# Two-layer transformer on one core: where GpSimd's wide additions, a layer's moments and the form of its norm stand in the second layer

## The chip, the core and the metric

The kernel runs on one core of one Trainium2 chip. The metric is the device time of one launch, in microseconds (us). A core has TensorE (PE, with its weight loads shown as PEld), VectorE (DVE), ScalarE (ACT), GpSimd (POOL) and SyncE (SP); each runs its own instruction stream in order and they meet in semaphores. The arrays in on-chip memory (SBUF) have 128 partitions; matmul results land in PSUM.

## The reference

The input is x of 32 sequences of 256 tokens of 128 features, so 8192 tokens. Each of two layers adds to x an attention branch and a feed-forward branch, both fed by the layer norm of x:

```python
x = L0_attn_x
xn = _layernorm(x, axis=-1)
x = x + _L0_attn_ref(xn, ...) + _L0_ffn_ref(xn, ...)
xn = _layernorm(x, axis=-1)
x = x + _L1_attn_ref(xn, ...) + _L1_ffn_ref(xn, ...)
```

Only the second layer matters here. Its attention uses positive random features: for each head of 8 columns, `comb = dn @ projection.T - norm_sq`, then `exp(comb - max(comb)) / sqrt(64) + 1e-6` for the queries and the keys, then products with the values and a normalisation. Its feed-forward branch goes twice (`C = 2`) through a router that takes the best 2 of 6 experts, six experts and two shared ones (each up, `silu(gate) * h`, down), a residual and an RMS norm:

```python
y = residual + z
y = y * jax.lax.rsqrt(jnp.mean(y * y, axis=-1, keepdims=True) + EPS) * norm_w[j]
```

## The kernel before, in words

The first layer is done by other blocks; its routed experts leave their rows in device memory (`slots_out`). `second_block` does the second layer. It cuts the 8192 tokens into 16 groups of 512 tokens (4 tiles of 128). A group needs two passes of the feed-forward branch, its cycles 0 and 1, and in each cycle half of its attention. A pass is called a run: 32 runs, in the order (side 0, cycle 0), (side 1, cycle 0), (side 0, cycle 1), (side 1, cycle 1), which are runs j = 0, 1, 2, 3 of one iteration. `over_runs` writes, for each engine, a loop of 7 iterations of four runs, with the last iteration written out behind it. A run has eight slots, k = 0 to 7, one for each of the two shared and six routed experts. Each engine has a function `slot(k, prev, run, nxt, far)` that says what it issues in a slot: work of the run itself, tail work of the run before (`prev`, slots 0 to 4), and preparation of the run behind (`nxt`) and of the one after that (`far`). The loop turns between slots 4 and 5 of a run j = 0. So the order on every engine is fixed in the code, and nothing is scheduled at run time.

What VectorE does in a slot: `silu` (L1641, then L1647 for a shared expert, or L1651 and L1656 for a routed one); in slots 0, 1, 2 and 4 a `feature`, which is a maximum over PSUM (L1676, adds to the semaphore `f_own`) and the subtraction of it (L1678); in slot 7 the router of `nxt` (L1620 to L1628); in slot 0 the attention's denominators (L1708); in slot 3 the RMS norm of `prev` (L1668). For a new group, so where `nxt` has cycle 0 (run is j = 3 or j = 0), it also does `moments` in slot 1 (L1728, L1732) and `norm` in slot 3 (L1737).

What GpSimd does: it fetches the routed rows of a new group by indirect DMA into `yr` (`fetch`, L1467, slots 5 and 6, two runs ahead), multiplies them by their weight (L1475) and adds them to x (L1479), both written in slot 0 of the run before the group's first; it gives the inverse deviation in slot 2 (L1443, L1445) and the inverse root mean square (L1506, L1508); it splits the turned input of `nxt` into a rounded and a rest part in slot 5 (`halve`: L1451 and L1453); it makes `res` = x plus the projection's bias in slot 7 of a cycle-0 run (L1517); and it adds the finished feed-forward to `res` in slot 4 behind a cycle-1 run (L1512), after which SyncE stores the group. L1475, L1479, L1512, L1517, L1451 and L1453 are the wide ones, over 128 x 512 elements. All of them start as soon as their operands are there and GpSimd has reached them.

TensorE does the matmuls of gate, up and down (L134 to L136, L2009), of the features (L1923, L1934) and the turns (L1901, L1977). ScalarE evaluates tanh, exp and the copies out of PSUM.

Of the kernel before, what the change touches and what calls it, by code (L numbers as in the profile page):

```python
# [25 lines left out]
P = 128  # L26
# [3 lines left out]
GROUP = 4  # L30
# [1225 lines left out]
def second_block(nc, core, out_dram, slots_out, wide_dram, kq_dram):  # L1256
# [14 lines left out]
    with ExitStack() as ctx:  # L1271
# [151 lines left out]
        def _(pool):  # L1423
# [46 lines left out]
            def add_rows(r):  # L1470

                rows = bass.ds(r.group * GROUP, GROUP)
                pool.wait_ge(y_in, 64 * r.group + 64)
                carry_wait(core, pool)
                pool.tensor_tensor(yr[:, :, :], yr[:, :, :], core.weight[:, rows].unsqueeze(2).broadcast_to([P, GROUP, P]),  # L1475
                                   ALU.mult).then_inc(share_ready, 1)
                pool.wait_ge(share_ready, r.group + 1 + BASE)
                carry_wait(core, pool)
                pool.tensor_tensor(core.x[:, rows, :], core.x[:, rows, :], yr[:, :, :], ALU.add).then_inc(x_ready, 1)  # L1479

            def head(r):
                place_of(r)
                fetch(r, range(GROUP))
                add_rows(r)
                inverse_std(r)
                halve(r)
                place_of(Run(0, 1))
                fetch(Run(0, 1), range(GROUP))

            def slot(k, prev, run, nxt, far):  # L1490
# [6 lines left out]
                if nxt and nxt.cyc == 0 and k == 0:  # L1497
                    add_rows(nxt)
# [10 lines left out]
                if k == 4 and prev and prev.cyc == 1:  # L1509
                    pool.wait_ge(cur_ready, 4 * prev.b + 4 + BASE)  # L1510
                    pool.wait_ge(read[OUT], prev.b + 1 + BASE)
                    pool.tensor_tensor(res[:, prev.side], res[:, prev.side], cur[:, prev.side, CYCLES],  # L1512
                                       ALU.add).then_inc(fin_done, 1)
                if k == 7 and run.cyc == 0:
                    pool.wait_ge(written, 16 * run.group - 16 + BASE)
                    carry_wait(core, pool)
                    pool.tensor_tensor(res[:, run.side], core.x[:, bass.ds(run.group * GROUP, GROUP), :],  # L1517
                                       field(core, "pb").unsqueeze(1).broadcast_to([P, GROUP, P]),
                                       ALU.add).then_inc(res_ready, 1)
# [62 lines left out]
        def _(dve):  # L1582
# [165 lines left out]
            def slot(k, prev, run, nxt, far):  # L1748
# [15 lines left out]
                if nxt and nxt.cyc == 0:  # L1764
                    if k == 1:
# [435 lines left out]
```

## Time and profile before

| what | value |
|---|---|
| median of 3 timed runs | 2208.49 us (2202.17 to 2211.93) |
| the profiled execution's own time | 2197.03 us |
| its span in the trace | 2194.9 us |
| PE busy | 1817.9 us, 83% |
| DVE busy | 1797.9 us, 82% |
| ACT busy | 1138.9 us, 52% |
| POOL busy | 592.0 us, 27% |

The page's slices (40 of 55 us each, a digit is the tenth of the slice that the engine was busy) read for DVE `6675888888888873438998988989989989989997`. The second layer is the part from about 970 us on, the last 22 or so slices. There DVE stands at 8 and 9 throughout. Instructions are named by their line (L1737) and by the program's names: `s_cur<-x,s_mv,s_rstd` writes `s_cur` and reads `x`, `s_mv`, `s_rstd`. Busy time means that an instruction was in execution; it does not say that it advanced all that time.

### The profile page before, as it was taken

Reading aid. Unit: us, or ns where it says so; the run is one execution under the profiler, and the core shown is the slowest. Engines: PE = TensorE matmul, PEld = TensorE weight load, DVE = VectorE, ACT = ScalarE, POOL = GpSimd, SP = SyncE. Lnnn points to the kernel's source line nnn. Section 1 sums busy time; section 2 is a strip of 40 time slices with the busy share of each in tenths; the row PEclk is TensorE's granted clock in tenths of the full one; section 3 lists DMA queues with packets and bytes.
Section 4 is the critical chain, followed back from the end, with each engine's and each line's share of the span. In section 5 each row is a group of like instructions: output and inputs, shape, how many; then the busy total and the mean of one; then the engine's idle time right before and its main releaser. Section 6 shows DMA issues by size and latency. Waiting matters only on the chain.

```text
span 2194.9 us, 45538 instructions
## 1 busy us (share of the span) xinstructions
PE 1817.9 (83%) x12976; PEld 1351.3 (62%) x12976; DVE 1797.9 (82%) x3794; ACT 1138.9 (52%) x1822; POOL 592.0 (27%) x835
## 2 busy tenths in 40 slices
PE   7123999999999995958988879889889889798897
PEld 7111555555566554746766767667667667676675
DVE  6675888888888873438998988989989989989997
ACT  3000555555555552416655656656556556556565
POOL 3002344444444441031221230321312211302210
PEclk9985999999999997979999999999999999999999
DMA  6002333333333313622322322232323223232322
GB/s 247 14 0 66 106 106 105 102 99 103 101 107 103 108 47 105 185 68 82 95 78 83 88 74 87 85 96 76 99 74 97 78 69 91 80 91 78 102 78 68
DMA packets 162675, 198.58 MB, mean 90 GB/s; under 512 B 18704, under 2 KB 105712, under 8 KB 162272
## 3 DMA queue, kind: packets, MB, share of 16 engines
q1 hardware_dynamic: 158368, 188.17, 28.7%
q0 software_dynamic: 4160, 8.53, 1.4%
q8 instruction: 83, 1.36, 0.3%
q14 instruction: 64, 0.52, 0.1%
HBM read 125.15 MB, written 54.53 MB: 82 GB/s over the span
## 4 chain that ended last, share of the span: by engine, by line
DVE 25%; PE 18%; issue 9%; ACT 2%; DVEq 1%; DMA 1%; POOL 1%; SPq 0%; POOLq 0%; ACTq 0%
DVE s_gh L1641 6%; PE s_ps_d L2009 6%; DVE s_gh L1651 4%; DVE s_fmax L1676 3%; DVE s_h L1656 2%; PE s_ps_c L1923 1%; DVE s_cur L1737 1%; PE s_ps_u L134 1%; PE s_ps_u L136 1%; PE s_ps_u L135 1%; DVE s_cur L1668 1%; DVE s_above L1622 1%; PE s_ps_n L1955 1%; PE s_ps_c L1914 1%; ACT s_h L1793 1%
## 5 line engine op out<-in xcount | busy, mean ns | idle before, releaser
L813 DVE TENSOR_REDUCE a_mx<-a_ps_a 128x2 f32<-128x512 f32 x512 | 328.2, 681 | 73.5 <-PE a_ps_a L975 69.7
L909 ACT ACTIVATE a_ex<-a_ps_s 128x1024 f32<-128x1024 f32 x256 | 261.8, 1023 | 184.8 <-PE a_ps_s L996 181.8
L2009 PEld LDWEIGHTS s_ps_d<-pack,s_h 128*128 128x128 f32 x2048 | 266.0, 198 | 100.8 <-DVE s_h L1656 54.0
L2009 PE MATMUL s_ps_d<-pack,s_h 128*128 128x128 f32 x2048 | 295.9, 289 | 33.7 <-DVE s_h L1656 17.8
L1793 ACT ACTIVATE s_h<-s_ps_u,s_half_ub 128x512 f32<-128x512 f32 x256 | 176.2, 688 | 206.5 <-PE s_ps_u L136 206.5
L1798 ACT ACTIVATE s_th<-s_ps_g,s_half_b 128x512 f32<-128x512 f32 x256 | 174.3, 681 | 121.7 <-PE s_ps_g L136 73.1
L975 PE MATMUL a_ps_a<-a_kz,a_qs 128*128 128x512 f32 x512 | 186.9, 430 | 23.0 <-DMA a_kz<-a_ks 12.6
L1641 DVE SCALAR_TENSOR_TENSOR s_gh<-s_ps_g,s_gate_b,s_h 128x512 f32<-128x512 f32 x256 | 190.4, 744 | 13.1 <-issue 11.7
L996 PE MATMUL a_ps_s<-a_qm,a_kz 128*128 128x256 f32 x1024 | 191.1, 308 | 0.0
L134 PE MATMUL s_ps_g<-s_x_hi,s_gate_hi 128*128 128x512 f32 x256 | 124.3, 486 | 52.9 <-DVE s_gh L1641 30.8
L1011 PE MATMUL a_ps_o<-a_ex,a_vs 128*32 128x256 f32 x2048 | 163.6, 391 | 3.5 <-ACT a_ex L909 1.3
L1676 DVE TENSOR_REDUCE s_fmax<-s_ps_c 128x16 f32<-128x1024 f32 x128 | 155.3, 1213 | 6.4 <-PE s_ps_c L1923 6.3
L1678 DVE TENSOR_TENSOR s_feat<-s_ps_c,s_fmax 128x1024 f32<-128x1024 f32 x128 | 156.7, 1224 | 4.4
L996 PEld LDWEIGHTS a_ps_s<-a_qm,a_kz 128*128 128x128 f32 x1024 | 142.4, 189 | 18.7 <-issue 15.7
L1656 DVE TENSOR_TENSOR s_h<-s_gh,s_wide_w 128x512 f32<-128x512 f32 x192 | 132.9, 692 | 17.1 <-DVE s_gh L1651 12.7
L1804 ACT ACTIVATE s_feat<-s_feat 128x1024 f32<-128x1024 f32 x128 | 134.6, 1051 | 17.0 <-DVE s_feat L1678 17.0
L1506 POOL TENSOR_SCALAR s_msq<-s_msq 128x4 f32<-128x4 f32 x32 | 6.2, 194 | 505.8 <-ACT s_sq L1870 505.8
L1651 DVE SCALAR_TENSOR_TENSOR s_gh<-s_th,s_gh 128x512 f32<-128x512 f32 x192 | 136.8, 712 | 6.6
L134 PE MATMUL s_ps_u<-s_x_hi,s_up_hi 128*128 128x512 f32 x256 | 127.2, 497 | 0.0
L1923 PE MATMUL s_ps_c<-s_stack_p,s_rows 128*128 128x256 f32 x512 | 95.1, 309 | 37.9 <-DVE s_feat L1678 30.0
L975 PEld LDWEIGHTS a_ps_a<-a_kz,a_qs 128*128 128x128 f32 x512 | 89.4, 192 | 56.4 <-ACT a_full L903 19.0
L1923 PEld LDWEIGHTS s_ps_c<-s_stack_p,s_rows 128*128 128x128 f32 x512 | 70.2, 193 | 57.1 <-DVE s_feat L1678 45.5
(325 smaller groups left out, 3902.9 us busy)
## 6 DMA issues: line engine op xcount, KB each, us to landing
s_wide_w<-wide_dram SPq DMA_DIRECT2D x192, 256.0 KB, 3.4
s_rows<-kq_dram SPq DMA_DIRECT2D x96, 256.0 KB, 4.1
stack<-a_halves SPq DMA_DIRECT2D x64, 256.0 KB, 2.0
a_kz<-a_ks SPq DMA_DIRECT2D x256, 64.0 KB, 2.1
a_ks<-stack SPq DMA_DIRECT2D x96, 128.0 KB, 2.7
a_qs<-stack SPq DMA_DIRECT2D x96, 128.0 KB, 2.6
kq_dram<-s_kq_hi SPq DMA_DIRECT2D x32, 256.0 KB, 3.4
kq_dram<-s_kq_lo SPq DMA_DIRECT2D x32, 256.0 KB, 3.5
```

The lines of the kernel that those rows point to most:

```text
L134: pe.matmul(out, lh, rh, start=start, stop=False)
L813: dve.tensor_reduce(mx[:, r.par, t, 4 * g + 2 * jp:4 * g + 2 * jp + 2], ps_a[place % 2][:, :].rearrange("p (h k) -> p h k", h=2), AX.X, AL ...
L909: act.activation(ex[:, u % 2], ps_s[u % 2][:, :].rearrange("p (j q) -> p j q", j=4), ACT.Exp).then_inc(exped, 1)
L975: pe.matmul(ps[:, :], qs[:, r.par, g, t * P:(t + 1) * P], kz[:, r.par, g, 2 * jp:2 * jp + 2, :], start=True, stop=True).then_inc(rows_made, 1)
L996: last = pe.matmul(ps_s[u % 2][:, j * SEQ:(j + 1) * SEQ], kz[:, b.par, g, j, kt * P:(kt + 1) * P], qm[:, g, :], start=True, stop=True)
L1641: dve.scalar_tensor_tensor(gh[:, x % 2], ps_g[x % 2][:, :], gate_b[:, x:x + 1], h[:, x % 2], ALU.add, ALU.mult).then_inc(gh_ready, 1)
L1651: dve.scalar_tensor_tensor(gh[:, x % 2], th[:, x % 2], 1.0, gh[:, x % 2], ALU.add, ALU.mult).then_inc(full_ready, 1)
L1656: dve.tensor_tensor(h2[:, x % 2], gh[:, x % 2], wide_w[:, e % WIDE, :], ALU.mult).then_inc(h2_ready, 1)
L1676: dve.tensor_reduce(fmax[:, i % 2, :], ps, AX.X, ALU.max).then_inc(f_own, 1)
L1793: act.activation(h[:, x % 2], ps_u[:, :], ACT.Identity, bias=half_ub[:, x:x + 1], scale=0.5).then_inc(h_ready, 1)
L1923: last = pe.matmul(ps_c[:, 4 * M * g:4 * M * g + 4 * M], rows[:, g, kq, tiles(t)], stack_p[:, :], start=True, stop=True)
L2009: last = pe.matmul(ps_d[:, tiles(t)], h2[:, x % 2, tiles(t)], step(x)[4], start=x == 0 and t == 0, stop=x == STEPS - 1 and t == GROUP - 1, ...
```

## The change

Four edits in `second_block`:

1. GpSimd's wide additions get one more wait, `beside_feature(run, i)`: they start only once VectorE has finished the maximum of feature i of the run. `add_rows` is split: the multiplication (`share_rows`) stays in slot 0 and waits for the maximum of feature 0; the addition moves to slot 1 and waits for that of feature 1.
2. `res` = x + bias moves from slot 7 of a cycle-0 run to slot 1 of the next run, and waits for the maximum of feature 1. The addition that finishes a group stays in slot 4 and waits for the maximum of feature 3 (only where there is a following run).
3. `moments` moves from slot 1 to slot 2 on VectorE.
4. `norm` is a `scalar_tensor_tensor` whose second tensor is the inverse deviation, broadcast along the row, and no longer a `tensor_scalar` with two per-partition scalars.

```diff
+            def beside_feature(run, i):
+
+                pool.wait_ge(f_own, 4 * run.b + i + 1 + BASE)
+                carry_wait(core, pool)
+
+            def share_rows(r, run=None):
+
                 pool.wait_ge(y_in, 64 * r.group + 64)
                 carry_wait(core, pool)
-                pool.tensor_tensor(yr[:, :, :], yr[:, :, :], core.weight[:, rows].unsqueeze(2).broadcast_to([P, GROUP, P]),
+                if run:
+                    beside_feature(run, 0)
+                pool.tensor_tensor(yr[:, :, :], yr[:, :, :], core.weight[:, bass.ds(r.group * GROUP, GROUP)].unsqueeze(2).broadcast_to([P, GROUP, P]),
                                    ALU.mult).then_inc(share_ready, 1)
+
+            def add_rows(r, run=None):
+
+                rows_of = bass.ds(r.group * GROUP, GROUP)
                 pool.wait_ge(share_ready, r.group + 1 + BASE)
                 carry_wait(core, pool)
-                pool.tensor_tensor(core.x[:, rows, :], core.x[:, rows, :], yr[:, :, :], ALU.add).then_inc(x_ready, 1)
+                if run:
+                    beside_feature(run, 1)
+                pool.tensor_tensor(core.x[:, rows_of, :], core.x[:, rows_of, :], yr[:, :, :], ALU.add).then_inc(x_ready, 1)
...
                 if nxt and nxt.cyc == 0 and k == 0:
-                    add_rows(nxt)
+                    share_rows(nxt, run)
+                if nxt and nxt.cyc == 0 and k == 1:
+                    add_rows(nxt, run)
+                if k == 1 and prev and prev.cyc == 0:
+                    pool.wait_ge(written, 16 * prev.group - 16 + BASE)
+                    carry_wait(core, pool)
+                    beside_feature(run, 1)
+                    pool.tensor_tensor(res[:, prev.side], core.x[:, bass.ds(prev.group * GROUP, GROUP), :],
+                                       field(core, "pb").unsqueeze(1).broadcast_to([P, GROUP, P]),
+                                       ALU.add).then_inc(res_ready, 1)
...
                 if k == 4 and prev and prev.cyc == 1:
                     pool.wait_ge(cur_ready, 4 * prev.b + 4 + BASE)
                     pool.wait_ge(read[OUT], prev.b + 1 + BASE)
+                    if run:
+                        beside_feature(run, 3)
                     pool.tensor_tensor(res[:, prev.side], res[:, prev.side], cur[:, prev.side, CYCLES],
                                        ALU.add).then_inc(fin_done, 1)
-                if k == 7 and run.cyc == 0:
...
-                    dve.tensor_scalar(cur[:, r.side, 0, t, :], core.x[:, r.group * GROUP + t, :], mv[:, t, 0:1],
-                                      rstd[:, t:t + 1], ALU.subtract, ALU.mult).then_inc(xn_ready, 1)
+                    dve.scalar_tensor_tensor(cur[:, r.side, 0, t, :], core.x[:, r.group * GROUP + t, :], mv[:, t, 0:1],
+                                             rstd[:, t:t + 1].broadcast_to([P, P]), ALU.subtract, ALU.mult).then_inc(xn_ready, 1)
...
                 if nxt and nxt.cyc == 0:
-                    if k == 1:
+                    if k == 2:
                         moments(nxt)
```

The added lines shift the numbers: L1475 becomes L1481, L1479 L1491, L1517 L1518, L1506 L1528, L1508 L1530, L1512 L1536, and VectorE's lines stand 18 higher (L1676 is L1694, L1737 is L1755).

GpSimd in the loop, before, from the finishing addition in a run j = 3 to the multiplication of the new group's rows; ISA and REGISTER_ALU rows compute a wait's number or an address:

```order
L1512 TENSOR_TENSOR s_res<-s_res,s_cur 128x512 [waits s_read_OUT,s_cur_ready]
L1460 ISA [waits s_x_ready]
L1460 COPY s_place<-slot 128x4
L1461 REGISTER_ALU
L1467 DMA s_yr<-slots_out,s_place 128x128 [waits s_place_ready]
L1467 DMA s_yr<-slots_out,s_place 128x128
L1449 ISA
L1451 CAST s_x_hi<-s_curt 128x512 [waits s_read_TURN]
L1453 TENSOR_TENSOR s_x_lo<-s_curt,s_x_hi 128x512 [waits s_hi_ready]
L1467 DMA s_yr<-slots_out,s_place 128x128 x2
L1473 ISA
L1475 REGISTER_ALU [waits s_y_in]
```

The same stretch now:

```order
L1472 REGISTER_ALU [waits s_read_OUT,s_cur_ready]
L1536 TENSOR_TENSOR s_res<-s_res,s_cur 128x512 [waits s_f_own]
L1460 ISA [waits s_x_ready]
L1460 COPY s_place<-slot 128x4
L1461 REGISTER_ALU
L1467 DMA s_yr<-slots_out,s_place 128x128 [waits s_place_ready]
L1467 DMA s_yr<-slots_out,s_place 128x128
L1449 ISA
L1451 CAST s_x_hi<-s_curt 128x512 [waits s_read_TURN]
L1453 TENSOR_TENSOR s_x_lo<-s_curt,s_x_hi 128x512 [waits s_hi_ready]
L1467 DMA s_yr<-slots_out,s_place 128x128 x2
L1477 ISA
```

Nothing changes place here, but the first addition now waits for `s_f_own`, and the fetches and the two instructions of `halve` stand behind it in the same queue.

VectorE around slots 1 and 2 of a run j = 3, before, from the last of the statistics in slot 1:

```order
L1728 BN_STATS s_stats<-x 128x6
L1729 REGISTER_ALU
L1732 BN_AGGR s_mv<-s_stats 128x2 x4
L1675 REGISTER_ALU
L1676 TENSOR_REDUCE s_fmax<-s_ps_c 128x16
L1677 REGISTER_ALU
L1678 TENSOR_TENSOR s_feat<-s_ps_c,s_fmax 128x1024
L1639 REGISTER_ALU
L1641 SCALAR_TENSOR_TENSOR s_gh<-s_ps_g,s_gate_b,s_h 128x512
L1646 REGISTER_ALU
L1647 SCALAR_TENSOR_TENSOR s_h<-s_th,s_gh 128x512
```

and now, to the first of the statistics:

```order
L1693 REGISTER_ALU
L1694 TENSOR_REDUCE s_fmax<-s_ps_c 128x16
L1695 REGISTER_ALU
L1696 TENSOR_TENSOR s_feat<-s_ps_c,s_fmax 128x1024
L1657 REGISTER_ALU
L1659 SCALAR_TENSOR_TENSOR s_gh<-s_ps_g,s_gate_b,s_h 128x512
L1664 REGISTER_ALU
L1665 SCALAR_TENSOR_TENSOR s_h<-s_th,s_gh 128x512
L1743 ISA
L1746 ISA
L1746 BN_STATS s_stats<-x 128x6
```

The statistics (BN_STATS, BN_AGGR) move behind feature 1 and the expert work of slot 2; the features, the subtraction and the expert instructions keep their order.

## Rows read from the trace of the kernel before

**Rows 1.** Busy time by engine (windows), 1180 to 2150 us; columns: window, length, busy, PEclk, DMA

```profile
1180.00:2150.00 970.00, 856.53 (x6136) 683.98 (x6135) 891.07 (x1653) 592.67 (x1040) 210.09 (x237) 0.98 0.29 85
```

**Rows 2.** Timeline of DVE: the denominators, one row a run; start, length

```profile
1484.65 0.24 DVE L1708 TENSOR_SCALAR s_den<-s_ps_m 128x16 f32<-128x16 f32 x2
...
1518.29 0.25 DVE L1708 TENSOR_SCALAR s_den<-s_ps_m 128x16 f32<-128x16 f32 x2
...
1553.85 0.25 DVE L1708 TENSOR_SCALAR s_den<-s_ps_m 128x16 f32<-128x16 f32 x2
...
1593.86 0.26 DVE L1708 TENSOR_SCALAR s_den<-s_ps_m 128x16 f32<-128x16 f32 x2 [1.39 <-PE s_ps_m L1977]
```

**Rows 3.** Groups by line, DVE, whole span; count, busy us, mean ns, idle before

```profile
L1651 DVE SCALAR_TENSOR_TENSOR s_gh<-s_th,s_gh 128x512 f32<-128x512 f32 x192 | 136.8, 712 | 6.6
...
L1668 DVE SCALAR_TENSOR_TENSOR s_cur<-s_acc,s_rms,pack 128x128 f32<-128x128 f32 x128 | 36.3, 344 | 2.0 <-POOL s_rms L1508 2.0
...
L1737 DVE TENSOR_SCALAR s_cur<-x,s_mv,s_rstd 128x128 f32 (+1 forms) x64 | 31.2, 548 | 1.6 <-POOL s_rstd L1445 1.6
...
L1622 DVE TENSOR_TENSOR s_above<-s_gb 128x144 f32<-128x144 f32 x32 | 24.2, 758 | 0.0
...
L1620 DVE TENSOR_TENSOR s_gb<-s_g,pack 128x24 f32<-128x24 f32 x32 | 15.0, 470 | 1.1
```

**Rows 4.** One line's instructions, whole span: count, ns minimum/median/maximum, first and last start

```profile
L1620 DVE TENSOR_TENSOR s_gb<-s_g,pack x32: 182/184/993, 983.3 to 2143.9; 128x24 f32<-128x24 f32 x32
L1622 DVE TENSOR_TENSOR s_above<-s_gb x32: 299/301/1439, 983.8 to 2144.3; 128x144 f32<-128x144 f32 x32
L1651 DVE SCALAR_TENSOR_TENSOR s_gh<-s_th,s_gh x192: 691/692/1383, 1005.2 to 2180.2; 128x512 f32<-128x512 f32 x192
L1678 DVE TENSOR_TENSOR s_feat<-s_ps_c,s_fmax x128: 1223/1224/1226, 994.5 to 2170.0; 128x1024 f32<-128x1024 f32 x128
L1641 DVE SCALAR_TENSOR_TENSOR s_gh<-s_ps_g,s_gate_b,s_h x256: 734/743/753, 995.6 to 2179.4; 128x512 f32<-128x512 f32 x128
```

**Rows 5.** Timeline of POOL and DVE, a router in slot 7; in brackets, idle before

```profile
1545.92 1.29 POOL L1479 TENSOR_TENSOR x<-x,s_yr 128x512 f32 x1 [0.27 <-POOL s_yr L1475]
...
1545.95 1.43 DVE L1622 TENSOR_TENSOR s_above<-s_gb 128x144 f32<-128x144 f32 x1
```

**Rows 6.** Timeline of DVE: a norm beside nothing, then slots 3 to 6, run j = 3

```profile
975.50 1.11 DVE L1737 TENSOR_SCALAR s_cur<-x,s_mv,s_rstd 128x128 f32<-128x128 f32 x4 [1.61 <-POOL s_rstd L1445]
...
1570.59 2.07 DVE L1737 TENSOR_SCALAR s_cur<-x,s_mv,s_rstd 128x128 f32 x4
...
1575.94 1.22 DVE L1678 TENSOR_TENSOR s_feat<-s_ps_c,s_fmax 128x1024 f32<-128x1024 f32 x1
...
1582.38 0.69 DVE L1656 TENSOR_TENSOR s_h<-s_gh,s_wide_w 128x512 f32<-128x512 f32 x1 [0.19 <-DVE s_gh L1651]
```

**Rows 7.** Timeline of POOL over the same slots

```profile
1570.76 1.31 POOL L1512 TENSOR_TENSOR s_res<-s_res,s_cur 128x512 f32<-128x512 f32 x1 [3.45 <-DVE s_cur L1668]
...
1576.31 1.28 POOL L1453 TENSOR_TENSOR s_x_lo<-s_curt,s_x_hi 128x512 fp32r<-128x512 f32 x1
...
1583.04 1.04 POOL L1475 TENSOR_TENSOR s_yr<-s_yr,weight 128x512 f32<-128x512 f32 x1 [2.94 <-DMA s_yr<-slots_out,s_place]
```

**Rows 8.** Timeline of DVE and POOL where GpSimd comes second

```profile
1310.51 0.69 DVE L1656 TENSOR_TENSOR s_h<-s_gh,s_wide_w 128x512 f32<-128x512 f32 x1
...
1310.61 1.06 POOL L1451 CAST s_x_hi<-s_curt 128x512 fp32r<-128x512 f32 x1 [2.11 <-ACT s_curt L1821]
```

**Rows 9.** Waits of DVE, whole span: us in total, times, longest

```profile
DVE s_v L1692 <- PE s_ps_m L1939: 17.1, 7, 3.6
...
DVE s_den L1708 <- PE s_ps_m L1977: 10.0, 8, 1.4
```

**Rows 10.** Busy time by engine around a late denominator

```profile
1584.00:1588.00 4.00, 2.73 (x28) 1.66 (x26) 3.76 (x10) 2.57 (x5) 1.37 (x2) 1.00 0.73 179
...
1592.00:1596.00 4.00, 4.00 (x24) 3.51 (x23) 2.54 (x7) 1.37 (x2) 0.00 (x0) 0.80 0.00 0
```

More of the change, by code:

```diff
@@ L1468, in fetch @@
                                             bass.IndirectOffsetOnAxis(place[:, r.side, t:t + 1], 0)).then_inc(y_in, 16)
-            def add_rows(r):
-                rows = bass.ds(r.group * GROUP, GROUP)
+            def beside_feature(run, i):
+                pool.wait_ge(f_own, 4 * run.b + i + 1 + BASE)
+                carry_wait(core, pool)
+            def share_rows(r, run=None):
                 pool.wait_ge(y_in, 64 * r.group + 64)
                 carry_wait(core, pool)
-                pool.tensor_tensor(yr[:, :, :], yr[:, :, :], core.weight[:, rows].unsqueeze(2).broadcast_to([P, GROUP, P]),
+                if run:
+                    beside_feature(run, 0)
+                pool.tensor_tensor(yr[:, :, :], yr[:, :, :], core.weight[:, bass.ds(r.group * GROUP, GROUP)].unsqueeze(2).broadcast_to([P, GROUP, P]),
                                    ALU.mult).then_inc(share_ready, 1)
+            def add_rows(r, run=None):
+                rows_of = bass.ds(r.group * GROUP, GROUP)
                 pool.wait_ge(share_ready, r.group + 1 + BASE)
                 carry_wait(core, pool)
-                pool.tensor_tensor(core.x[:, rows, :], core.x[:, rows, :], yr[:, :, :], ALU.add).then_inc(x_ready, 1)
+                if run:
+                    beside_feature(run, 1)
+                pool.tensor_tensor(core.x[:, rows_of, :], core.x[:, rows_of, :], yr[:, :, :], ALU.add).then_inc(x_ready, 1)
             def head(r):
@@ L1483, in head @@
                 fetch(r, range(GROUP))
+                share_rows(r)
                 add_rows(r)
@@ L1511, in slot @@
                     pool.wait_ge(read[OUT], prev.b + 1 + BASE)
+                    if run:
+                        beside_feature(run, 3)
                     pool.tensor_tensor(res[:, prev.side], res[:, prev.side], cur[:, prev.side, CYCLES],
                                        ALU.add).then_inc(fin_done, 1)
-                if k == 7 and run.cyc == 0:
[L1515 to L1519, printed above, removed]
             over_runs(pool, head, slot)
```

## The prediction

> **What bounds the kernel now.** I read the busy time by windows first, then the groups by line, then the spread of single lines, and last the timelines of VectorE and GpSimd side by side. In the second layer VectorE is busy 891.07 of 970 us, 92%, against 88% for TensorE and 22% for GpSimd [rows 1]. That busy time is not all work. The group L1622 has a mean of 758 ns and L1620 one of 470 [rows 3], while their medians are 301 and 184 and their longest 1439 and 993 [rows 4]: most executions are short and a part is stretched. The timeline shows by what. GpSimd's addition L1479 starts at 1545.92 and lasts 1.29 us; VectorE's L1622, issued at 1545.95, lasts 1.43 [rows 5] and so ends only after it. Both read two operands in SBUF. The norm's four instructions take 1.11 us where GpSimd is quiet and 2.07 where its L1512 starts 0.17 us after the first of them [rows 6, 7]. The reverse is there too: L1451 starts 0.10 us behind VectorE's L1656 and takes 1.06 us [rows 8]. So whoever comes second waits. Where VectorE reads PSUM and one SBUF operand it does not: L1678 stays within 1223 to 1226 ns in 128 executions and L1641 within 734 to 753 in 256 [rows 4], though GpSimd's two-operand L1453 lay from 1576.31 to 1577.59 beside an L1678 that started at 1575.94 and the L1641 behind it [rows 6, 7].
>
> Does a stretched VectorE instruction cost time? The denominators L1708 mark one point of each run [rows 2]. From 1484.65 to 1518.29 is 33.64 us, a run without a router stall; from 1518.29 to 1553.85, the next, with the two router instructions stretched, 35.56. The difference, 1.92 us, is the stretch: 1.43 - 0.30 = 1.13 on L1622 [rows 4, 5], and the rest, about 0.8, on L1620. It passes through in full.
>
> **What the change removes.** The wide additions get a place in which VectorE works from PSUM. Behind a maximum come L1678 and L1641, 1.22 + 0.74 us [rows 4], about 1.9 with the overlap of their ends, before anything reads two SBUF tensors. An addition of 1.31 us [rows 7] fits if it starts within 0.6 us; L1479 starts 0.27 us behind the multiplication that it waits for [rows 5], which I take as the price of a wait with its counter. The terms:
>
> - L1620: 32 x (470 - 184) ns = 9.2 us [rows 3, 4].
> - L1622: 32 x (758 - 301) ns = 14.6 us [rows 3, 4].
> - The norm: 14 of the 16 groups are handled inside the stretch where L1512 goes beside it, each losing 2.07 - 1.11 = 0.96 us [rows 6]: 13.4 us.
> - L1651, stretched by L1517 in slot 5: 192 x (712 - 692) ns = 3.8 us [rows 3, 4].
>
> Together 41.0 us.
>
> **What it may give besides.** Behind two router stalls TensorE has run short of work (2.73 us busy of 4 at 1584), then its granted clock stands at 0.80 over 1592 to 1596 [rows 10], a mixture of 1.2 and 2.4 GHz, and VectorE waits 1.39 us for the denominators at 1593.86 [rows 2]. Such waits sum to 10.0 us in 8 places [rows 9]. Bounds: 0, if the clock falls all the same, and 10.0. TensorE runs short because VectorE stalls, and the cause goes, so I take 7.
>
> **What it adds.** The queue behind the moved additions is the point. In slot 5 of run j = 3, `halve` stands behind L1512 and two fetches. Before, L1453 starts 1576.31 - 1570.76 = 5.55 us after L1512 [rows 7]. Now L1512 starts about 0.2 us after the maximum, which ends as L1678 starts at 1575.94 [rows 6], so near 1576.1, and L1453 near 1581.7. There VectorE has the L1651 and L1656 of slot 6, the latter at 1582.38 [rows 6]; both read two SBUF operands. L1453 holds them up by anything from 0 to its own 1.28 us [rows 7]; it reaches the gap between the two, so I take 0.9. Seven such runs have a `nxt`: 6.3 us. In run j = 0 `halve` is as late, but the loop turns there and VectorE waits for TensorE's values anyway, 17.1 us in 7 places [rows 9]; I take nothing, bounds 0 and 7 x 1.28 = 9.0.
>
> The multiplication in slot 0 must have its rows. Its start was 12.28 us after L1512's (1583.04 against 1570.76 [rows 7]); now the rows are there near 1588.4. Feature 0 follows the denominators at 1593.86 [rows 2], or some 3 to 4 us earlier once the stalls are gone: 2 to 5 us to spare, and the wait costs nothing. `moments` in slot 2 reads x one feature's subtraction and two expert instructions behind the start of L1479, 1.22 + 0.74 + 0.69 = 2.7 us after the maximum against about 1.6 for the addition to end: hidden. The move itself is the same work in another slot. The inverse deviation then ends beside feature 2, and norm in slot 3 has it in time. SyncE's store waits for L1512, and the next work in its queue waits for keys that are made only after feature 3's subtraction: hidden, and about 2 us late if not. `res` made in slot 1 is read in slot 3: hidden, by the whole of slot 2.
>
> The norm's new form: L1668 has it (one per-partition scalar, two SBUF tensors, 128 elements) with a mean of 344 ns [rows 3]. The old one, freed of its stalls, has (64 x 548 - 14 x 960) / 64 = 338. 64 x 6 ns = 0.4 us lost. The ends are 0 and the 4.3 us of the next paragraph's arithmetic, which needs only the slope of rows: (692 - 184) / (512 - 24) = 1.04 ns an element [rows 4], so half of 128 elements is 67 ns, times 64.
>
> The Trainium skill (VectorE: DVE Perf Modes, "Mode 2×_2P — use both read ports for one tensor") says that an fp32 `tensor_scalar` from SBUF to SBUF can go at two elements a cycle, and a form with a second tensor cannot. That speaks against this edit: by it the new norm would take 67 ns longer, 4.3 us in all, and the sum would be 37.4 where it is 41.3. The trace does not show the halved rate in the old form, whose 338 ns stand beside 344.
>
> **The sum.** 41.0 + 7 - 6.3 - 0.4 = 41.3 us. Against the profiled execution's own 2197.0 us (span 2194.9) that is 2155.7. The median shown is 2208.5, 11.5 above that execution; the timed runs spread over 10 us, and nothing in the change touches what made them longer. I forecast from the median: 2208.5 - 41.3 = 2167 us.
>
> **The rivals.**
>
> *A. The late `halve` eats more.* If L1453 costs its full 1.28 us in both kinds of window and the clock falls as before: 41.0 - 14 x 1.28 - 0.4 = 22.7, so 2186 us. For it: exclusive waiting both ways [rows 8], and two-operand work in more than half of a slot. Against: the loop's idle time covers j = 0.
>
> *B. More comes back.* If TensorE's shorter idle also keeps its clock at the loop's turn, half of the 17.1 us of waits for values [rows 9] goes, with all 10.0 of the others: 41.0 + 10 + 8.5 - 6.3 - 0.4 = 53, so 2156 us. Against: that wait has a longer member of 3.6 us, which looks like more than a clock.
>
> *C. The change does not do what it says.* If GpSimd needs 1 us or more between the maximum and its start, each of the 28 additions L1479 and L1512 ends some 0.4 us or more past L1641 and stretches the next two-operand instruction. At 1.5 us that is 28 x 0.9 = 25, with A's 18 there is no gain: 41.0 - 25 - 18 = -2, so 2210 us. Against: the 0.27 us [rows 5].
>
> *D. Slower.* The rows of a new group come so late behind L1512 that the multiplication, the addition and then `moments` in slot 2 hold VectorE. Price: 1 us for each us of lateness, in the 7 runs j = 3. From the landing near 1588.4, multiplication and addition need 2.6 us, and `moments` stands some 8 us behind the denominators, so at about 1598 to 1602; it starts to cost when the rows are 7 us later than now, and decides when they are over 14 us later (7 x 7.5 = 53 us, the 41 and 0.5% of 2208): 2220 us. Against: the fetches' wait is 2.94 us [rows 7].
>
> **How the numbers follow.** The forecast has 0.57, with its own range of 2158 to 2176; A (and what lies between it and the forecast) 0.20; B 0.12; C 0.08, of which a good half is within 0.5%; D 0.03. The range from 2149 to 2192 holds the forecast, A and B with the 5 us that medians of such runs scatter. A measurement of this kernel can tell about 0.5%, 11 us, from no change. Faster by more than that: 0.57 + 0.20 + 0.12 + 0.02 = 0.91; within it 0.06; slower 0.03.
>
> **What would show it.** In the profile of the changed kernel the means of L1638 and L1640 (the router's, before L1620 and L1622) should stand at their medians near 184 and 301, and four norm instructions (L1755) should take 1.1 us. The longest of L1674 or L1669 (before L1656 and L1651) should reach 1.3 to 2 us in runs j = 3, beside L1453. L1696 and L1659 should keep 1226 and 753 ns; if they don't, the place was wrong. The waits of the denominators for TensorE should be under 3 us in total, with the granted clock at 1.00 there. The time between two denominators of runs without a group's preparation should stay at 33.3 and that of the run with a router stall fall from 35.6 to 33.7. The prediction is wrong if VectorE gets idle time in place of its stalls, above all ahead of the maxima of feature 1, which have lost the cover of `moments`.

## The result, and the profile after

| | before | after |
|---|---|---|
| median | 2205.33 us (2199.51 to 2211.93, 6 runs) | 2156.43 us (2148.12 to 2157.65, 6 runs) |
| the profiled execution's own time | 2197.03 us | 2148.12 us |
| its span | 2194.9 us | 2146.3 us |
| PE, DVE busy | 1817.9, 1797.9 us | 1808.2, 1765.1 us |

The ratio is 0.9771, 95% interval 0.9745 to 0.9796: some 49 us faster. 2167 us were forecast, 41 us less than the 2208.5 from which the prediction started. What follows compares one profiled execution of each kernel; both lie about 8 us below their kernel's median, and that of the kernel after is the fastest of its six.

One line's instructions over the whole span, of the kernel after (count, ns minimum/median/maximum, first and last start). The first two answer to L1620 and L1622 of [rows 4], the third to L1651, the next two to L1678 and L1641, the last to the norm of [rows 3]:

```profile
L1638 DVE TENSOR_TENSOR s_gb<-s_g,pack x32: 182/184/186, 985.6 to 2095.8; 128x24 f32<-128x24 f32 x32
L1640 DVE TENSOR_TENSOR s_above<-s_gb x32: 301/301/304, 986.1 to 2096.3; 128x144 f32<-128x144 f32 x32
L1669 DVE SCALAR_TENSOR_TENSOR s_gh<-s_th,s_gh x192: 691/692/1809, 1007.4 to 2131.6; 128x512 f32<-128x512 f32 x192
L1696 DVE TENSOR_TENSOR s_feat<-s_ps_c,s_fmax x128: 1224/1225/1226, 996.5 to 2121.4; 128x1024 f32<-128x1024 f32 x128
L1659 DVE SCALAR_TENSOR_TENSOR s_gh<-s_ps_g,s_gate_b,s_h x256: 734/743/752, 997.6 to 2130.9; 128x512 f32<-128x512 f32 x128
L1755 DVE SCALAR_TENSOR_TENSOR s_cur<-x,s_mv,s_rstd x64: 342/346/351, 977.8 to 2018.4; 128x128 f32<-128x128 f32 x64
```

Router and norm have no stretched execution left: 184, 301 and 346 ns are now also near the maxima. The subtraction and the `silu` over PSUM kept 1225 and 743 ns beside the moved additions. Of the lines shown only L1669 has long ones, up to 1809 ns.

Waits of VectorE after, whole span (us in total, times, longest); the denominators, 10.0 us in [rows 9], have no line any more, and the values (`s_v`) fell from 17.1:

```profile
DVE s_kq_lo L1704 <- ACT s_kq_hi L1846: 11.7, 28, 1.7
DVE s_gh L1659 <- issue: 10.4, 5, 2.3
...
DVE s_v L1710 <- PE s_ps_m L1957: 7.8, 4, 3.3
```

The late `halve`, timeline of GpSimd (start, length, in brackets the idle time before) and then of VectorE, a run j = 3 after:

```profile
1692.93 1.31 POOL L1536 TENSOR_TENSOR s_res<-s_res,s_cur 128x512 f32<-128x512 f32 x1 [7.57 <-DVE s_fmax L1694]
...
1695.19 1.17 POOL L1467 DMA_INDIRECT s_yr<-slots_out,s_place  x1 [0.83 <-POOL s_place L1460]
...
1697.62 0.62 POOL L1451 CAST s_x_hi<-s_curt 128x512 fp32r<-128x512 f32 x1
1698.33 1.26 POOL L1453 TENSOR_TENSOR s_x_lo<-s_curt,s_x_hi 128x512 fp32r<-128x512 f32 x1
```

```profile
1692.78 1.23 DVE L1696 TENSOR_TENSOR s_feat<-s_ps_c,s_fmax 128x1024 f32<-128x1024 f32 x1
...
1695.43 0.69 DVE L1674 TENSOR_TENSOR s_h<-s_gh,s_wide_w 128x512 f32<-128x512 f32 x1
...
1697.56 0.74 DVE L1659 SCALAR_TENSOR_TENSOR s_gh<-s_ps_g,s_gate_b,s_h 128x512 f32<-128x512 f32 x1
1698.34 1.80 DVE L1669 SCALAR_TENSOR_TENSOR s_gh<-s_th,s_gh 128x512 f32<-128x512 f32 x1
1700.33 0.69 DVE L1674 TENSOR_TENSOR s_h<-s_gh,s_wide_w 128x512 f32<-128x512 f32 x1 [0.19 <-DVE s_gh L1669]
```

L1536 starts 0.15 us behind the maximum's end (the subtraction L1696 starts there) and is done before two-operand work begins. L1453 starts 5.40 us after it, 0.01 us ahead of L1669, which takes 1.80 us where 0.69 is usual. That happens in all seven runs j = 3.

**Where the 49 us went.** The denominators mark the runs, as in [rows 2]. From the first to the last of the 32: 1155.1 us before (1026.47 to 2181.55), 1105.0 after (1027.98 to 2132.98), so 50.1 us less, and 1.5 us were lost ahead of the first. By kind of run, sums of the distances:

| runs | before, us | after, us | less |
|---|---|---|---|
| 7 of j = 1 | 235.4 | 235.5 | 0 |
| 7 of j = 2 | 250.4 | 235.8 | 14.6 |
| 7 of j = 3 | 279.6 | 262.7 | 16.9 |
| 6 of j = 0 in which the loop turns | 256.2 | 238.8 | 17.5 |
| the last 4 | 133.4 | 132.2 | 1.2 |

By groups of VectorE's instructions, between the same two marks, the router takes 24.8 us less, the norm 13.1, the waits for the denominators 10.0 and those for the values 9.2 less, and L1669 and L1674 together 5.7 more. Together that is 51.4, against the 50.1 between the marks; smaller groups make up the difference.

A run j = 2 holds one stretched router: at 1518.29 of before it lasts 35.56 us, it lasts 1.88 us longer than the same run after, and L1620 and L1622 are 1.91 us longer in it. The runs at the turn gained more than their norm, whose four instructions went from 2.07 to 1.14 us, 6 x 0.93 = 5.6 us. At the turn TensorE waits and then VectorE waits for it. Timeline of TensorE, the first gate matmul behind two turns, before:

```profile
1314.58 0.77 PE L134 MATMUL s_ps_g<-s_x_hi,s_gate_hi 128*128 128x512 f32 x1 [4.31 <-issue]
...
1466.48 0.47 PE L134 MATMUL s_ps_g<-s_x_hi,s_gate_hi 128*128 128x512 f32 x1 [3.06 <-issue]
```

and VectorE's wait for the values there:

```profile
1321.54 0.49 DVE L1692 TENSOR_TENSOR s_v<-s_ps_m,pack 128x128 f32<-128x128 f32 x2 [3.59 <-PE s_ps_m L1939]
...
1472.24 0.49 DVE L1692 TENSOR_TENSOR s_v<-s_ps_m,pack 128x128 f32<-128x128 f32 x2 [1.21 <-PE s_ps_m L1939]
```

Before, three of six turns look like the first of each pair; after, five have issue waits of 2.72 to 3.13 us and 0.47, and one has 0.76:

```profile
1587.32 0.47 PE L134 MATMUL s_ps_g<-s_x_hi,s_gate_hi 128*128 128x512 f32 x1 [2.72 <-issue]
...
1876.47 0.76 PE L134 MATMUL s_ps_g<-s_x_hi,s_gate_hi 128*128 128x512 f32 x1 [3.12 <-issue]
```

0.47 and 0.77 us for the same matmul are the two levels of TensorE's clock: the granted clock reads 1.00 (2.4 GHz) over 1466.50 to 1466.95 and 0.50 (1.2 GHz) over 1314.60 to 1315.30, both before. The first matmul doesn't tell the whole of it. Over the 6 us behind it the clock is (windows; the first two of before, the other three of after):

```profile
1314.58:1320.58 6.00, 6.00 (x44) 4.87 (x46) 2.13 (x3) 1.37 (x2) 0.00 (x0) 0.50 0.21 63
1466.48:1472.48 6.00, 6.00 (x53) 4.85 (x54) 2.63 (x6) 1.76 (x3) 0.82 (x1) 0.72 0.11 31
...
1587.32:1593.32 6.00, 6.00 (x61) 5.03 (x62) 3.32 (x7) 2.58 (x6) 2.65 (x3) 1.00 0.13 30
1731.12:1737.12 6.00, 6.00 (x52) 4.80 (x53) 2.57 (x6) 1.76 (x3) 2.23 (x3) 0.72 0.09 28
1876.47:1882.47 6.00, 6.00 (x42) 4.87 (x46) 2.34 (x4) 1.38 (x2) 2.22 (x3) 0.50 0.07 25
```

In these two traces the time of the run goes with it. Three turns of before and two of after have 0.72 there and last 41.3 to 41.6 and 40.4 to 40.5 us: about 1 us apart, which is the norm. The rest of the 17.5 us is in the other turns. Before has three with an issue wait over 4 us and a clock of 0.50 to 0.56 (43.9 to 44.0 us), after none; after has three at a clock of 1.00 (38.6 to 38.8 us), before none, and one at 0.50 (41.7 us).

### The profile page after: what moved, and what is told of

Same layout as the page of the kernel before. It is cut to its first block, busy times and chain, and to the rows that moved or that the text cites. A ratio compares the mean times of both kernels' runs of the same rounds, so it can differ in the third digit from the quotient of the medians.

```text
span 2146.3 us, 45648 instructions
## 1 busy us (share of the span) xinstructions
PE 1808.2 (84%) x12976; PEld 1339.5 (62%) x12976; DVE 1765.1 (82%) x3794; ACT 1139.4 (53%) x1822; POOL 589.3 (27%) x835
## 4 chain that ended last, share of the span: by engine, by line
PE 23%; DVE 21%; issue 7%; ACT 2%; DVEq 1%; POOL 1%; DMA 1%; ACTq 0%; POOLq 0%; SPq 0%
PE s_ps_d L2027 7%; DVE s_gh L1659 5%; DVE s_gh L1669 4%; DVE s_h L1674 2%; PE s_ps_c L1941 2%; DVE s_fmax L1694 2%; PE s_ps_u L134 2%; PE s_ps_u L136 1%; PE s_ps_u L135 1%; PE s_ps_n L1973 1%; PE s_ps_c L1932 1%; PE s_ps_g L134 1%; PE s_ps_d L2036 1%; DVE s_acc L1679 1%; PE s_ps_g L136 1%
## 5 line engine op out<-in xcount | busy, mean ns | idle before, releaser
L2027 PEld LDWEIGHTS s_ps_d<-pack,s_h 128*128 128x128 f32 x2048 | 259.8, 194 | 107.6 <-DVE s_h L1674 60.2
L2027 PE MATMUL s_ps_d<-pack,s_h 128*128 128x128 f32 x2048 | 288.5, 284 | 39.4 <-DVE s_h L1674 22.8
L1659 DVE SCALAR_TENSOR_TENSOR s_gh<-s_ps_g,s_gate_b,s_h 128x512 f32<-128x512 f32 x256 | 190.6, 744 | 13.9 <-issue 10.4
L1694 DVE TENSOR_REDUCE s_fmax<-s_ps_c 128x16 f32<-128x1024 f32 x128 | 155.4, 1214 | 6.0 <-PE s_ps_c L1941 6.0
L1696 DVE TENSOR_TENSOR s_feat<-s_ps_c,s_fmax 128x1024 f32<-128x1024 f32 x128 | 156.8, 1225 | 4.4
L1674 DVE TENSOR_TENSOR s_h<-s_gh,s_wide_w 128x512 f32<-128x512 f32 x192 | 133.9, 697 | 17.1 <-DVE s_gh L1669 12.7
L1669 DVE SCALAR_TENSOR_TENSOR s_gh<-s_th,s_gh 128x512 f32<-128x512 f32 x192 | 140.6, 733 | 6.6
L1518 POOL TENSOR_TENSOR s_res<-x,pack 128x512 f32<-128x512 f32 x16 | 17.6, 1097 | 335.8 <-DVE s_fmax L1694 335.8
L136 PE MATMUL s_ps_g<-s_x_lo,s_gate_hi 128*128 128x512 f32 x256 | 103.0, 402 | 0.0
```

Of the source, the lines that this page charges most:

```text
L1659: dve.scalar_tensor_tensor(gh[:, x % 2], ps_g[x % 2][:, :], gate_b[:, x:x + 1], h[:, x % 2], ALU.add, ALU.mult).then_inc(gh_ready, 1)
L1669: dve.scalar_tensor_tensor(gh[:, x % 2], th[:, x % 2], 1.0, gh[:, x % 2], ALU.add, ALU.mult).then_inc(full_ready, 1)
L1674: dve.tensor_tensor(h2[:, x % 2], gh[:, x % 2], wide_w[:, e % WIDE, :], ALU.mult).then_inc(h2_ready, 1)
L1694: dve.tensor_reduce(fmax[:, i % 2, :], ps, AX.X, ALU.max).then_inc(f_own, 1)
L2027: last = pe.matmul(ps_d[:, tiles(t)], h2[:, x % 2, tiles(t)], step(x)[4], start=x == 0 and t == 0, stop=x == STEPS - 1 and t == GROUP - 1, ...
```

## The experiments

Ratios are to the kernel before, run beside each on the same chip. Its median was 2203.0 us for rows_only, finish_only, norm_only and halve_gap, 2205.0 for vector_filler, halve_gap_j3, before_flat and after_flat, and 2196.7 for halve_flat and bias_only.

### The rows' two steps and the moments alone (rows_only)

```diff
+            def share_rows(r, run=None):
...
+                if run:
+                    beside_feature(run, 0)
...
+            def add_rows(r, run=None):
...
+                if run:
+                    beside_feature(run, 1)
...
-                    if k == 1:
+                    if k == 2:
                         moments(nxt)
```

> The kernel before with only the new group's multiplication and addition put beside features 0 and 1, and the moments in slot 2 (which that needs). Theory 1 (stalls passed through in full, and TensorE's clock kept by them): the router's stretch of 9.2 + 14.6 + 1 us goes, and with it the 10.0 us of waits for the denominators, so 35 us less than before, near 2170; the waits for the denominators go under 1 us, the granted clock stands at 1.00 there. The norm stays at 2.07 us beside L1512. Rival (the clock falls for a reason of its own): 25 us less, near 2180, and about 10 us of such waits remain. If the wait for the values at the loop's turn also shrinks here, its 9 us belong to this edit and the time is near 2161.

Measured: 2161.86 us, ratio 0.9818 (0.9794 to 0.9842), 40 us less. The router has no stretched execution left (L1635, the L1620 of before, at 182/184/186 ns), and no denominator is waited for; the norm still has a mean of 548 ns. The router's 24.8 us and the denominators' 10.0 explain 35, and the turns did the rest: they last 41.1 to 42.3 us where before three lasted 44, and the waits for the values are 4.0 us less. So the largest part needs neither the finishing addition nor the norm's form. The move of the moments is in this run too and was not tried alone.

### The finishing addition alone (finish_only)

```diff
                     pool.wait_ge(read[OUT], prev.b + 1 + BASE)
+                    if run:
+                        beside_feature(run, 3)
                     pool.tensor_tensor(res[:, prev.side], ...
```

> The kernel before with only the finishing addition held until the maximum of feature 3. Theory 1: the 14 norms fall from 2.07 to 1.11 us (13.4 us), and L1453 behind two fetches stretches L1651 in slot 6 of the seven runs j = 3 by 1.1 us each (7.8 us): 6 us less than before, near 2199, and up to 15 less if the wait for the values at the loop's turn shrinks by the 9 us seen in the changed kernel. Rival (holding the addition moves the stall only): no change within 3 us. A norm still over 1.2 us would speak against both.

Measured: 2187.23 us, ratio 0.9925 (0.9904 to 0.9947), 16 us less. By lines (count, busy, mean ns, idle before), the norm is freed, and L1658, the first of the expert's two instructions over SBUF, is stretched in slot 6:

```profile
L1658 DVE SCALAR_TENSOR_TENSOR s_gh<-s_th,s_gh 128x512 f32<-128x512 f32 x192 | 146.5, 763 | 6.6
L1744 DVE TENSOR_SCALAR s_cur<-x,s_mv,s_rstd 128x128 f32 (+1 forms) x64 | 17.8, 340 | 1.6 <-POOL s_rstd L1445 1.6
```

Seven L1658 take 1.80 us, beside the late L1453. Between the first and the last denominators (1033.37 to 2174.69) it is 1141.3 us, 13.8 less than before. VectorE's busy time there is only 6.0 us less (1057.95 to 1051.92): the norm lost 13.5 us of stretches and the router 12.5 (its means are 306 and 510 ns where there were 470 and 758), but L1658, L1663 and two small instructions of the router took back 20.3. The rest of the gain is waits: the denominators' went from 10.0 to 5.5 us and the values' from 17.1 to 9.2, while the maxima now wait 4.7 us more for TensorE. The six turns last 245.6 us where they lasted 256.2. So this edit alone mostly moves the stalls; only with the rows' steps beside features 0 and 1 do they go.

### The norm's new form alone (norm_only)

```diff
-                    dve.tensor_scalar(cur[:, r.side, 0, t, :], core.x[:, r.group * GROUP + t, :], mv[:, t, 0:1],
-                                      rstd[:, t:t + 1], ALU.subtract, ALU.mult)
+                    dve.scalar_tensor_tensor(cur[:, r.side, 0, t, :], core.x[:, r.group * GROUP + t, :], mv[:, t, 0:1],
+                                             rstd[:, t:t + 1].broadcast_to([P, P]), ALU.subtract, ALU.mult)
```

> The kernel before with only the norm's form changed. Theory 1 (rows): 64 instructions 6 to 10 ns longer, 0.4 to 0.6 us, no change that the time shows; the first two norm instructions beside L1512 stay stretched, as the new form also reads two SBUF operands. Rival (the old form runs at two elements a cycle): 67 ns each, 4.3 us more. Third reading (only the old form was held by GpSimd): 13 us less.

Measured: 2201.58 us, ratio 1.0002 (0.9986 to 1.0019). One line's instructions:

```profile
L1737 DVE SCALAR_TENSOR_TENSOR s_cur<-x,s_mv,s_rstd x64: 337/343/1380, 976.6 to 2074.2; 128x128 f32<-128x128 f32 x64
```

The undisturbed instruction takes 343 ns in this form; 341 is the median of the old one in finish_only. The new form is held up by GpSimd like the old (maximum 1380), with a mean of 565 ns where there were 548. The form is worth nothing by itself, neither way.

### Useless work for VectorE where the stretches were (vector_filler)

The changed kernel with

```diff
+                if k == 7 and nxt and run.j in (2, 3):
+                    for u in range(2):
+                        dve.tensor_tensor(filler[:, u, :], field(core, "up"), field(core, "gw"), ALU.mult)
```

> The changed kernel, and in slot 7 of the runs j = 2 and 3, ahead of the router, two useless VectorE multiplications of 768 elements, about 1.9 us together, as long as the stretch of the router's instructions was before; GpSimd has no part in it. Theory 1 (a stalled VectorE starves TensorE, whose clock then falls, and the denominators come late): 14 x 1.9 = 26 us for the filler, and waits of VectorE for the denominators come back, up to 10 us, with the granted clock under 1 around them: 2183 to 2193. Rival (those waits went with something else in the change, such as GpSimd's traffic): 26 us and no such waits, near 2182.

Measured: 2189.9 us, ratio 0.9937 (0.9916 to 0.9957). 15 pairs of 1.82 us are 27 us and the time rose by some 40 (0.0166 x 2205 = 37, or 41 from span to span). Waits of VectorE, and the place of one of them (window: length, busy by engine, PEclk, DMA):

```profile
DVE s_den L1727 <- PE s_ps_m L1999: 12.4, 10, 1.7
```

```profile
1733.00:1737.00 4.00, 4.00 (x15) 3.38 (x15) 2.58 (x6) 1.06 (x2) 0.00 (x0) 0.50 0.00 0
```

The denominators' waits are back, in 10 of the 15 runs with a filler, with TensorE busy throughout and its granted clock at 0.50, the lower level, in this window (0.50 to 0.73 in the 3 us ahead of the ten). GpSimd's additions are where the change put them. So the wait comes from VectorE falling behind in slot 7, by whatever does it, and the price of a late VectorE is its own microseconds and then, in two cases of three, another 0.6 to 1.7 us of waiting for a TensorE whose clock has fallen.

### The late `halve` put ahead of the fetches (halve_gap, halve_gap_j3)

```diff
+                if k == 5 and nxt and nxt.cyc == 0:
+                    pool.wait_ge(h2_ready, 8 * run.b + 5 + BASE)
+                    carry_wait(core, pool)
+                    halve(nxt)
...
-                if k == 5 and nxt:
+                if k == 5 and nxt and nxt.cyc == 1:
```

The three dots stand for the fetches, which keep their text. In halve_gap_j3 the conditions are `run.j == 3` and `run.j != 3`.

> The changed kernel, with the rounding pair L1451 and L1453 of a cycle-0 nxt held until VectorE has ended the last instruction of slot 5's expert work, and put ahead of the fetches. VectorE then works from PSUM on the values, the keys' rest part and the next gate for about 2.3 us, and the pair needs 2.0 to 2.1. Theory 1: the seven stretched L1669 of 1.80 us return to 0.69 and the time falls by 8 us from the changed kernel, to about 2148. Rival 1 (the pair starts 0.3 us late): L1669 stays stretched by up to 0.4 us in each, 5 us less instead. Rival 2 (the fetches, now 2 us later, hold up the multiplication beside feature 0 or other work): no gain, or slower than the changed kernel.

Measured: 2147.82 us, ratio 0.9757 (0.9731 to 0.9782). By the ratios that is 3 us under the changed kernel, with intervals that overlap, where 8 were expected. The stretch of L1669 (here L1673) is gone (one line's instructions, halve_gap):

```profile
L1673 DVE SCALAR_TENSOR_TENSOR s_gh<-s_th,s_gh x192: 691/692/804, 1006.3 to 2130.0; 128x512 f32<-128x512 f32 x192
```

Runs j = 3 fell from 37.5 to 36.5 us, 7 us in all, but the six turns rose from 238.8 to 246 us, and four of six have a first gate matmul at 0.76 to 0.77. Either the pair's new place at the turn does that (theory A), or the turn varies by itself, by TensorE's issue wait and clock (theory B). The second kernel leaves the pair of the run j = 0 alone:

> As the kernel with the rounding pair in slot 5's gap, but only in runs j = 3; in runs j = 0, where the loop turns, the pair starts as in the changed kernel. In the first form the runs j = 3 took 36.5 us for 37.5, but the six runs with the turn 246 us together for 239. Theory A (the held pair has a part in that, as its place behind the turn was the only other difference): the turns return to 239 and the time is 7 us under the changed kernel. Theory B (the turn scatters by TensorE's wait for instructions and its clock, whatever GpSimd does): the six turns sum to anything between 238 and 250, and the time is within 4 us of the first form.

Measured: 2148.69 us, ratio 0.975 (0.9733 to 0.9767); turns of 40.4 to 41.7 us, 245 in all, and again four of six at 0.76 to 0.77. Theory A falls: nothing was moved at the turn here, and the turns did not go back to 239 us. It follows, too, that the 238.8 us of the kernel after may be in part that execution's: no turn of halve_gap_j3 has the clock of 1.00 that three of them have. What sets TensorE's clock there (issue waits of 3.0 us stood before either level) isn't settled; the next two runs take the turn away.

### The loop written out (before_flat, after_flat)

```diff
-            with eng.Fori(0, GROUPS // 2 - 1) as i:
+            for i in range(GROUPS // 2 - 1):
```

> The kernel before with the seven turns of the second layer's loop written out, so without branches. In the rows of before, runs j = 1 take 33.6 us inside the loop and 33.2 in the written-out end, runs with the turn 41.3 to 44.0. Expected: each turn gives back 4 to 7 us and each other run 0.4 to 0.7: 2203 less 6 x 5.5 and less 20 x 0.5, so near 2160. Rival (the longer instruction stream is fetched too slowly): waits marked issue all over, no gain.

Measured: 2143.13 us, ratio 0.9726 (0.9705 to 0.9748), 60 us less, and 17 us under what was expected; runs j = 0 last 36.1 us. Between the first and last denominators the six turns gave 40 us where 33 were expected, and the other runs 23 where 10 were (runs j = 3 alone 12.9, from 279.6 to 266.7).

> The changed kernel with its loop written out in the same way. Theory 1: of the change's 49 us about 41 are stretches, 10 the denominators' waits, 9 waits at the turn for TensorE's values that only a turn has, and about 9 are given back. Without turns the change is then worth 40 to 42 us, so this kernel is 41 us under the flat kernel before, near 2119. Rival (nothing of the gain sits at the turn): 49 us under it.

Measured: 2106.15 us, ratio 0.9555 (0.9537 to 0.9574). Without turns the change is worth 37 us by the medians. Between the first and last denominators it is 1092.1 against 1061.9, so 30.1; 5.6 more lie ahead of them in these two executions. VectorE's groups account for the 30.1: router 24.8, norm 13.1, L1651 4.5, the denominators' waits 2.8 (10.0 in the looped kernel), and on the other side 13.4 for a stretch that is now at every one of the 14 late `halve`s, and 1.5 for a wait ahead of one maximum. VectorE and then GpSimd, after_flat:

```profile
1120.96 0.69 DVE L1669 SCALAR_TENSOR_TENSOR s_gh<-s_th,s_gh 128x512 f32<-128x512 f32 x1
1121.69 1.64 DVE L1674 TENSOR_TENSOR s_h<-s_gh,s_wide_w 128x512 f32<-128x512 f32 x1
```

```profile
1120.43 0.62 POOL L1451 CAST s_x_hi<-s_curt 128x512 fp32r<-128x512 f32 x1
1121.13 1.65 POOL L1453 TENSOR_TENSOR s_x_lo<-s_curt,s_x_hi 128x512 fp32r<-128x512 f32 x1
```

L1453 starts in the middle of L1669, waits for its end and takes 1.65 us; L1674 waits for L1453. So the change is worth about 12 us less here than the 49 of the looped kernels. Three differences are seen in the groups: the 9.2 us of waits for the values aren't there to be taken, 7.2 of the denominators' 10.0 neither, and the late `halve` costs 13.4 us where it cost 8.8; against them stands L1651, which counts here.

### Both together (halve_flat)

> The written-out changed kernel (2106 us) with GpSimd's late pair L1451/L1453 put ahead of the fetches, held until the expert of slot 5 has its first multiplication. Theory: the 14 stretched halving subtractions L1674 (1.65 us instead of 0.69, 0.96 each, 13.4 us in all) are back at 0.69 and nothing takes their place, since no loop turns: 13 us less, about 2093 us. Rival: the loss at the turns in the looped form was not the turn's but the pair's new place (fetches of rows issued later, keys later); then the written-out form gains only 4 to 6 us, near 2101.

Measured: 2094.03 us, ratio 0.9525 (0.9501 to 0.9549), the fastest of all. From span to span it is 12.6 us under after_flat, near the 13 expected; by the ratios 7, with intervals that overlap. Timeline of VectorE and GpSimd at the place where L1674 was stretched:

```profile
1116.58 0.69 DVE L1673 SCALAR_TENSOR_TENSOR s_gh<-s_th,s_gh 128x512 f32<-128x512 f32 x1
1117.30 0.69 DVE L1678 TENSOR_TENSOR s_h<-s_gh,s_wide_w 128x512 f32<-128x512 f32 x1
...
1120.04 0.76 DVE L1673 SCALAR_TENSOR_TENSOR s_gh<-s_th,s_gh 128x512 f32<-128x512 f32 x1
```

```profile
1118.26 0.61 POOL L1451 CAST s_x_hi<-s_curt 128x512 fp32r<-128x512 f32 x1 [2.07 <-DVE s_h L1678]
1118.95 1.29 POOL L1453 TENSOR_TENSOR s_x_lo<-s_curt,s_x_hi 128x512 fp32r<-128x512 f32 x1
```

The pair waits for the second expert instruction and lies beside work over PSUM; of 0.96 us each time, 0.07 are left. Runs j = 3 and j = 0 fell from 36.1 and 36.0 to 35.3 and 35.2 us.

### The bias alone (bias_only)

```diff
+                if k == 1 and prev and prev.cyc == 0:
+                    pool.wait_ge(written, 16 * prev.group - 16 + BASE)
+                    carry_wait(core, pool)
+                    beside_feature(run, 1)
+                    pool.tensor_tensor(res[:, prev.side], core.x[:, bass.ds(prev.group * GROUP, GROUP), :],
...
-                if k == 7 and run.cyc == 0:
```

> The kernel before with one edit: GpSimd's addition of the bias (res = x + pb, L1517 of before) goes from slot 5 to slot 1 of the next run, behind feature 1's maximum. Theory: only the stretch of the subtraction L1651 goes, 192 x (712 - 692) ns = 3.8 us, so 0.9983 of the time, within what can be told from none; its mean falls to 691 to 693 ns. Rival: the free GpSimd lets the later work of slot 5 start earlier and shifts the pair L1451/L1453 onto other two-operand work: 0 to 5 us slower.

Measured: 2197.3 us, ratio 0.9998 (0.9984 to 1.0011). The mean fell from 712 to 694 ns, 3.5 us of busy time, and the time didn't follow. Why is seen in a run j = 1. VectorE before, with the stretched instruction, and the next denominators:

```profile
1201.38 1.02 DVE L1651 SCALAR_TENSOR_TENSOR s_gh<-s_th,s_gh 128x512 f32<-128x512 f32 x1
...
1203.47 0.88 DVE L1686 SCALAR_TENSOR_TENSOR s_kq_lo<-s_ps_c,pack,s_kq_hi 128x256 fp32r<-128x256 f32 x2
...
1214.28 0.25 DVE L1708 TENSOR_SCALAR s_den<-s_ps_m 128x16 f32<-128x16 f32 x2
```

and bias_only:

```profile
1203.09 0.69 DVE L1657 SCALAR_TENSOR_TENSOR s_gh<-s_th,s_gh 128x512 f32<-128x512 f32 x1
...
1205.18 0.88 DVE L1692 SCALAR_TENSOR_TENSOR s_kq_lo<-s_ps_c,pack,s_kq_hi 128x256 fp32r<-128x256 f32 x2 [0.27 <-ACT s_kq_hi L1834]
```

The stretch was 0.33 us, and behind it there is now a wait of 0.27 us for ScalarE, two instructions on. The run lasts 33.63 us before and 33.64 here; after, the same wait is 0.26 us.

## Why the prediction was right, and where it was off

**The diagnosis.** VectorE bound the layer, and its busy time held some 40 us in which two engines excluded each other. L1620, L1622 and the norm were forecast at 9.2 + 14.6 + 13.4 = 37.2 us, and came out at (470 - 184) x 32 = 9.2, (758 - 301) x 32 = 14.6 and, from the old form's mean of 548 to the new one's 346 ns, 64 x 202 ns = 12.9 for the norm, with what the new form costs already taken off. L1623, not in the sum, gave another 1.0 (488 to 458 ns). rows_only shows the router's part alone, and finish_only the norm's. The place was right: L1696 and L1659 kept their times, as the prediction asked.

**The step for L1651 failed.** It put 3.8 us on the path: in the looped kernel it is nearly nothing, since the stretched slot had slack for ScalarE behind it (bias_only), and some 0.7 us in the last four runs at most. The argument "it passes through in full" had been shown in slot 7 and was used in slot 5. With the loop written out, where runs j = 1 fall to 32.86 us, the same stretch counted.

**The denominators' waits** were put at 7 and all 10.0 went. vector_filler shows the mechanism: with VectorE late in slot 7 again, they return.

**The late `halve`** was foreseen in the right slot and runs, at 0.9 us each; it cost 1.80 - 0.69 = 1.11 each, 7.8 us in all where 6.3 were taken. The instruction stretched was L1669, not L1674, and there was one further L1674 of 1.65 us in a run j = 0, 1.0 us. L1453 stood ready when L1669 came and held it for nearly all of its 1.26 us: no gap took a part.

**The loop's turn was the largest miss.** The forecast took nothing there. Seven of the values' waits came to 17.1 us and four now make 7.8; ScalarE's results are still waited for at all six turns, but for 1.08 to 1.09 us in three and 0.40 to 0.43 in the others, where it was 1.08 to 1.09 in all six. Of the 17.5 us that the turns gave in the two traces, the norm explains 5.6, so 12 are the turn's own. How much of this is the change's is open: in halve_gap_j3, which does the same at the turn, the six last 245 us, and by that the turns gave 11 and their own part is 5.

That was rival B's part (8.5 us and all 10 of the other waits: 2156 us), and the median is rival B's 2156 us. B's sum holds the 3.8 of L1651 that didn't come and 6.3 for the late `halve` where 8.8 were lost, so its agreement is partly luck, as is the forecast's distance. B's reason, that TensorE keeps its clock behind the turn, is seen in three turns of the profiled execution of the kernel after (granted clock 1.00) and in none of rows_only, finish_only, halve_gap and halve_gap_j3. What these four and the kernel after share is that the long issue waits of 4.3 to 4.6 us are gone: one is left in their 30 turns (4.65 us, in halve_gap), where the kernel before had three in six, and norm_only, bias_only and vector_filler have two each. finish_only is among the five, although its router is still stretched in part. Why the issue wait shrinks was not found.

**The norm's form** was taken at a loss of 0.4 us, with an end at 4.3. norm_only gives 343 ns where the old form has 341. The Trainium skill (VectorE: DVE Perf Modes, "Mode 2×_2P — use both read ports for one tensor") would have the old form take two elements a cycle, by the prediction's estimate 67 ns less than the new one. The trace differs, by its 341 ns against 343, and the measurement decides.

**Rivals C and D.** GpSimd starts 0.15 us behind the maximum, not 1 us (C). Of its 16 multiplications of rows (L1481) only the first, at 972.07 and ahead of the loop, waits last for the rows, 1.8 us, as it did before; the other 15 wait last for the maximum (D).

## What to carry to other kernels

Compare the mean of an instruction's duration with its median before you call busy time work: a mean of 470 over a median of 184 ns gave the find, and the cure was to start the other engine's wide work by a semaphore at the moment when VectorE turns to PSUM. A stretched instruction costs nothing where its engine would otherwise have waited, so each place is priced by the distance between two marks around it, with and without. What stands in the same queue behind a delayed instruction is delayed too: put it ahead (the pair L1451/L1453), or it may land beside the next work over SBUF.

## What the runs showed of the chip

- VectorE and GpSimd, both over two SBUF operands of 128x512, exclude each other in both directions: 1.80 us for an L1669 behind an L1453 of 1.26, and 1.65 us for an L1453 that came second. Two tensors are not needed on either side: the norm's old form, with one tensor and two per-partition scalars, was held (2.07 us for 1.11), and so was GpSimd's L1451, which reads one tensor (1.06 us for 0.61). GpSimd's fetches took nothing from it: the L1674 at 1695.43 kept 0.69 us beside the L1467 at 1695.19.
- A VectorE that is 1.8 us late in slot 7 costs up to 1.7 us more, in 10 cases of 15, through a TensorE at a granted clock of 0.50 to 0.73.
- A turn of the loop costs 3 to 8 us: of the kernel before, runs j = 0 last 41.3 to 44.0 us looped and 36.1 written out, of the one after 38.6 to 41.7 and 36.0. Before, with 6 turns that is 256.2 - 6 x 36.1 = 40 of the 60 us that before_flat gained. Runs j = 1, with no turn in them, went from 33.64 to 33.12 us as well, which is not explained.
